# First minima and exponents of a cross-attention step on half banks, and transposes regrouped to follow them

## The chip, the cores and the metric

The kernel runs on one core of a Trainium2 chip. The metric is device time in microseconds (us) of one execution; of several executions the median is given. The profiler's span (first to last instruction) is a little shorter than the device time of the same execution. Engines are named as in the profile: PE (TensorE, matmuls), PEld (its weight loads), DVE (VectorE), ACT (ScalarE), POOL (GpSimd), SP (SyncE, which issues DMAs here).

## The reference

One block of a perceiver: cross attention from 32 queries to 257 context rows for each of 128 batches (16 heads of 8 channels, with a key mask), then self attention, then a feed-forward of 8 experts. Only the cross attention is touched:

```
energy = jnp.einsum('bhqd,bhkd->bhqk', Q, K) * scale
energy = jnp.where(m == 0, jnp.asarray(-1000000000.0, dtype=energy.dtype), energy)
attn = jax.nn.softmax(energy, axis=-1)
out = jnp.einsum('bhqk,bhkd->bhqd', attn, V)
```

The kernel computes energies with the sign turned, so the softmax's maximum is a minimum here, and the exponent takes `scale=-1.0`. The 257th key is treated apart, after the loop; the loop sees 256 keys (`KEYS`).

## The kernel before

A **step** p handles a pair of batches (e = 0 and 1); there are 64 steps (`NP`). In a step the 16 heads form four groups g = 0 to 3 of four heads. The energies of group g for both batches fill one PSUM bank: `EB[:, g, 0:256]` is batch e = 0, `EB[:, g, 256:512]` is e = 1, so a half bank is one batch of one group. Steps 0 to 7 and 60 to 63 are written out, steps 8 to 59 are 13 passes of a hardware loop over four steps each (`step_range`, L451); in the loop the addresses and the values waited for lie in registers.

Each engine has its own hand-written order inside a step, held together by semaphores:

- PE (`step`, L1122): `energies(p)`, four mask matmuls and eight energy matmuls, first e = 0 of all groups, then e = 1; `attend(p-2)`; `turn(p-1, 3)`; `keys(p+2)`; `turn(p, 0)`; `values(p+1)`; `turn(p, 1)`; `turn(p, 2)`. A `turn` transposes 128x512 exponents, four matmuls, into bank 7 (even) or bank 1 (odd).
- DVE (`step`, L1562): `key_minimum` 0 and 1 (a reduce of a whole bank to two columns, one for each batch), `evac_out(p-2)`, `key_minimum` 2 and 3, then `evac_turned` of (p-1, 3), (p, 0) and (p, 1), which copy transposed exponents from PSUM to `PT`, then `turn_context(p+3)`.
- ACT (`step`, L644): `evac_k(p+1)`, `evac_values(p)`, `evac_third(p-1)` (the copy of the third transposed unit), then eight `exponents`, two batches for each group, from PSUM to `PR` with sums to `STAT`.
- POOL spreads queries over heads (`queries_by_head`), makes the masks and adds the heads' outputs, a step or more ahead or behind.

Waits that matter: the first minimum waits for `pe_s`, which the last energy matmul of a step counts up. Exponents of group g wait for `dve_min`, the minimum of that group. `turn` waits for its two exponents (`act_exp`), and for its bank: `turn(p, 1)` until `evac_turned(p-1, 3)` has emptied bank 1, `turn(p, 2)` until `evac_turned(p, 0)` has emptied bank 7 (`ev_t`). The next `energies` wait until all eight exponents of the step have read the banks (`act_exp`, 8p).

Of the kernel before, what the change touches and what calls it, by code (L numbers as in the profile page):

```python
# [72 lines left out]
def perceiver_block(nc, x, ctx_in, mask, Wq, bq, Wk, bk, Wv, bv, Wo, bo,  # L73
# [6 lines left out]
    KC = (S2 - 1) // P  # L80
# [7 lines left out]
    KEYS = KC * P  # L88
# [3 lines left out]
    with ExitStack() as ctx:  # L92
# [7 lines left out]
        EB = ctx.enter_context(nc.psum_tensor("energy", [P, NG, 512], F32))  # L100
        banks67 = [ctx.enter_context(nc.psum_tensor(f"bank{i}", [P, 512], F32)) for i in (6, 7)]
        psum = [banks01[0][:, :], banks01[1][:, :]] + [EB[:, k, :] for k in range(NG)] \
# [44 lines left out]
        STAT = sb("STAT", [P, NT, BT, 2, NG])  # L147
# [23 lines left out]
        def sbc(name, shape, dt=F32):  # L171
            return cross.enter_context(nc.sbuf_tensor(name, shape, dt))
# [15 lines left out]
        VT = sbc("VT", [P, 4, 2 * KEYS])  # L188
        QB = sbc("QB", [P, 2, BT, 4, SQ])
        PR = sbc("PR", [P, BT, NG, KEYS])  # L190
        PT = sbc("PT", [P, 2, 2, NG, KEYS])
        cross.close()


# [247 lines left out]
        def wait_reuse(eng, s, v):  # L442

            if not (isinstance(v, int) and v <= 0):
                eng.wait_ge(s, v)

        def pair(i, r):

            return 4 * i + r, r % 4, 2 * i + r // 2

        def step_range(eng, step):  # L451

            for p in range(8):
                step(p // 4, p % 4)
            with eng.Fori(2, NP // 4 - 1) as i:
                for r in range(4):
                    step(i, r)
            for p in range(NP - 4, NP):
                step(p // 4, p % 4)
# [26 lines left out]
        def tr(o, i, n=P):  # L486
            return nc.tensor.transpose(o, i, ident[0:n, 0:n])  # L487
# [82 lines left out]
        def _(act):  # L570
# [43 lines left out]
            def evac_k(i, r):  # L614
                p, k, t = pair(i, r)
                act.wait_ge(pe_k, p + 1)
                wait_reuse(act, pe_s, p - 1)
                nc.scalar.activation(KS[:, k % 2, :], psum[0][:, :], ACT.Identity, bias=bias[:, 1:2])\  # L618
                    .then_inc(ev_k, 1)

# [3 lines left out]
                wait_reuse(act, pe_o, 2 * p - 6)  # L624
                nc.scalar.activation(VT[:, k, :], psum[6], ACT.Copy).then_inc(ev_w, 1)

            def exponents(i, r, g):
                p, k, t = pair(i, r)
                act.wait_ge(dve_min, 4 * p + (g + 1))
                for e in range(2):  # L630
                    b = 2 * (k % 2) + e
                    nc.scalar.activation(PR[:, b, g, :], EB[:, g, e * KEYS:(e + 1) * KEYS], ACT.Exp,  # L632
                                         bias=STAT[:, bass.ds(t, 1), b, 1, g:g + 1].rearrange("p a g -> p (a g)"),
                                         scale=-1.0,
                                         accum_out=STAT[:, bass.ds(t, 1), b, 0, g:g + 1]
                                         .rearrange("p a g -> p (a g)")).then_inc(act_exp, 1)

            def evac_third(i, r):
                p, k, t = pair(i, r)
                act.wait_ge(pe_t, 4 * p + 3)  # L640
                nc.scalar.activation(PT[:, k % 2, :, 2, :], psum[7].rearrange("p (e k) -> p e k", e=2), ACT.Copy)\
                    .then_inc(ev_u, 1)

            def step(i, r):  # L644
                p, k, t = pair(i, r)
                start = isinstance(p, int)
                if not (start and not 1 <= p < NP - 1):
                    evac_k(i, r + 1)
                if not (start and p < 1):
                    evac_values(i, r)  # L650
                    evac_third(i, r - 1)
                for g in range(NG):
                    exponents(i, r, g)


            evac_x(NT // 4 - 1, 1)
# [151 lines left out]
        def _(pool):  # L808
# [15 lines left out]

            def queries_by_head(t, k, first):
                if not first:
                    pool.wait_ge(pe_s, 2 * t - 2)
                nc.gpsimd.tensor_tensor(  # L828
                    QB[:, k, :, :, :],
                    QT[:, bass.ds(t * P, P)].rearrange("p (b a q) -> p b a q", b=BT, a=1).broadcast_to([P, BT, 4, SQ]),  # L830
                    headmask[:, :].rearrange("p (a h c) -> p a h c", a=1, c=1).broadcast_to([P, BT, 4, SQ]),
                    ALU.mult).then_inc(pool_q, 1)
# [188 lines left out]
        def _(pe):  # L1021
# [40 lines left out]
            def energies(i, r):  # L1062
                p, k, t = pair(i, r)
                pe.wait_ge(pool_m, p + 1)
                wait_reuse(pe, act_exp, 8 * p)
                for g in range(NG):
                    rows = slice(32 * g, 32 * g + 32)
                    mm(EB[:, g, :], SEL_Q[rows, :], MZ[rows, k, :, :].rearrange("p e k -> p (e k)"), stop=False)
                pe.wait_ge(ev_k, p + 1)
                if k % 2 == 0:  # L1070
                    pe.wait_ge(pool_q, t + 1)
                for e in range(2):
                    for g in range(NG):
                        rows = slice(32 * g, 32 * g + 32)
                        cols = slice(e * KEYS, (e + 1) * KEYS)
                        last = mm(EB[:, g, cols],
                                  QB[rows, (k // 2) % 2, 2 * (k % 2) + e, :, :].rearrange("p h q -> p (h q)"),
                                  KS[rows, k % 2, cols], start=False)
                last.then_inc(pe_s, 1)

            def turn(i, r, g):
                p, k, t = pair(i, r)
                pe.wait_ge(act_exp, 8 * p + (2 * g + 2))
                if g:
                    wait_reuse(pe, ev_t, 3 * p + g - 1)
                else:
                    wait_reuse(pe, ev_u, p)
                for e in range(2):
                    for j in range(KC):
                        col = (e * KC + j) * P  # L1090
                        last = tr(psum[1 if g % 2 else 7][:, col:col + P],
                                  PR[:, 2 * (k % 2) + e, g, j * P:(j + 1) * P])
                last.then_inc(pe_t, 1)

            def attend(i, r):
                p, k, t = pair(i, r)
                pe.wait_ge(ev_t, 3 * p + 3)
                pe.wait_ge(ev_u, p + 1)
                pe.wait_ge(ev_w, min(p + 3, NP) if isinstance(p, int) else p + 3)
                wait_reuse(pe, ev_o, p)  # L1100
                for e in range(2):
                    b = 2 * (k % 2) + e
                    for j in range(KC):
                        for g in range(NG):
                            c = (e * KC + j) * P + 32 * g
                            last = mm(psum[6][32 * g:32 * g + 32, b * P:(b + 1) * P], VT[:, k, c:c + 32],
                                      PT[:, k % 2, e, g, j * P:(j + 1) * P], start=(j == 0), stop=(j == KC - 1))
                    last.then_inc(pe_o, 1)

            def last_energies(half):  # L1110
# [338 lines left out]
        def _(dve):  # L1449
# [87 lines left out]
            turn_context(0, 1)  # L1537


            def key_minimum(i, r, g):  # L1540
                p, k, t = pair(i, r)
                b = 2 * (k % 2)
                if g == 0:
                    dve.wait_ge(pe_s, p + 1)
                V.tensor_reduce(STAT[:, bass.ds(t, 1), b:b + 2, 1, g:g + 1].rearrange("p a b g -> p (a b g)"),  # L1545
                                EB[:, g, :].rearrange("p (e k) -> p e k", e=2), AX_X, ALU.min).then_inc(dve_min, 1)

            def evac_out(i, r):
                q, k, t = pair(i, r)
# [3 lines left out]
                half = slice((k % 2) * 2 * P, (k % 2) * 2 * P + 2 * P)  # L1553
                V.tensor_copy(OC[:, (k // 2) % 2, half], psum[6][:, half]).then_inc(ev_o, 1)  # L1554

            def evac_turned(i, r, g):
                p, k, t = pair(i, r)
                dve.wait_ge(pe_t, 4 * p + (g + 1))
                V.tensor_copy(PT[:, k % 2, :, g, :], psum[1 if g % 2 else 7].rearrange("p (e k) -> p e k", e=2))\  # L1559
                    .then_inc(ev_t, 1)  # L1560

            def step(i, r):  # L1562
                p, k, t = pair(i, r)
                start = isinstance(p, int)
                last = start and p >= NP
                if not last:
                    key_minimum(i, r, 0)
                    key_minimum(i, r, 1)
                if not (start and p < 2):
                    evac_out(i, r - 2)  # L1570
                if not last:
                    key_minimum(i, r, 2)
                    key_minimum(i, r, 3)
                if not (start and p < 1):
                    evac_turned(i, r - 1, 3)
                if not last:
                    evac_turned(i, r, 0)
                    evac_turned(i, r, 1)
                if not (start and p + 3 >= NP):
                    turn_context(i, r + 3)  # L1580
# [319 lines left out]
```

## Time and profile before

| | |
|---|---|
| median of three runs | 743.39 us (743.17 to 743.88) |
| the profiled execution | 742.37 us, its span 740.6 us |
| PE busy in the span | 679.9 us, 92% |
| DVE busy | 589.6 us, 80% |
| ACT busy | 501.1 us, 68% |
| first `energies` to the last, steps 0 to 63 | from 33.1 to 421.0 us |

The steps fill more than half the span. An engine's busy time doesn't say what sets the length of a step; for that the starts of the instructions of one step are laid side by side, engine by engine, and each start is compared with the end of what it waited for. A timeline row gives the start, the time from the first start to the last end of so many equal instructions (x2), and in brackets the idle time ahead of it with what ended it. Equal instructions overlap by their last part, so two reduces of 0.68 us take 1.28 us. PE's ends are modelled, its starts are recorded.

### The profile page before, as it was taken

The page shows a single profiled execution, that of the slowest core. Times are in us where ns is not written, and L with a number is a line of the kernel's source. Part 1 is how long each engine was busy: PE and PEld are TensorE (multiplying, and loading weights), DVE is VectorE, ACT ScalarE, POOL GpSimd, SP SyncE. Part 2 cuts the span into 40 slices and gives each one's busy share as a digit, 9 for nine tenths or more (in the row PEclk, how much of TensorE's full clock was granted, in tenths as well). Part 3 has the DMA queues.
Part 4 walks back from the last instruction along what each step waited for, and adds up shares of the span by engine and source line. Part 5 has one row for each costly group of instructions (what it writes and reads, how often), then busy time and mean ns, then how long its engine had stood idle before and what let it go on. Part 6 is the DMA issues. An engine that isn't in the chain of part 4 may idle for free.

```text
span 740.6 us, 29051 instructions
## 1 busy us (share of the span) xinstructions
PE 679.9 (92%) x9915; PEld 529.4 (71%) x9915; DVE 589.6 (80%) x1398; ACT 501.1 (68%) x1563; POOL 416.8 (56%) x439
## 2 busy tenths in 40 slices
PE   3899999999999999999999966799999859999994
PEld 2477777777777777777777746677777638888894
DVE  6488888888888888888888768498888866779484
ACT  2688888888888888888888834355555444545551
POOL 4775545464545646455455269377777658207375
PEclk9999999999999999999999979599999959999997
DMA  7433444444444444444446364000000020003621
GB/s 173 94 80 77 90 85 94 91 90 87 87 92 92 91 91 90 88 91 95 87 85 116 50 183 125 2 4 5 1 0 2 3 72 1 1 2 108 221 85 41
DMA packets 186527, 55.06 MB, mean 74 GB/s; under 512 B 146708, under 2 KB 184856, under 8 KB 186466
## 3 DMA queue, kind: packets, MB, share of 16 engines
q1 hardware_dynamic: 183344, 49.88, 31.7%
q0 software_dynamic: 1824, 3.96, 1.6%
q8 instruction: 40, 0.66, 0.4%
q10 hardware_dynamic: 1298, 0.40, 0.3%
q14 instruction: 21, 0.17, 0.1%
HBM read 44.51 MB, written 8.83 MB: 72 GB/s over the span
## 4 chain that ended last, share of the span: by engine, by line
PE 84%; DVE 5%; POOL 4%; ACT 3%; issue 2%; DMA 1%; POOLq 0%; ACTq 0%; DVEq 0%
PE bank L484 38%; PE energy L484 23%; PE bank L487 22%; ACT PR L632 1%; POOL SX L931 1%; POOL xn L822 1%; POOL TQ L923 1%; DMA X<-in_x 1%; DVE stats L1502 1%; PE energy L487 1%; POOL COEF L916 0%; POOL out L1014 0%; DVE stats L1640 0%; DVE STAT L1545 0%; DVE SX L1681 0%
## 5 line engine op out<-in xcount | busy, mean ns | idle before, releaser
L632 ACT ACTIVATE PR<-energy,STAT 128x256 f32<-128x256 f32 x512 | 234.3, 483 | 54.6 <-DVE STAT L1545 54.6
L1545 DVE TENSOR_REDUCE STAT<-energy 128x512 f32 (+1 forms) x256 | 164.4, 685 | 45.5 <-PE energy L484 45.5
L487 PE MATMUL bank<-ident,PR 128*128 128x128 f32 x1024 | 159.0, 281 | 1.5 <-ACT PR L632 1.5
L487 PEld LDWEIGHTS bank<-ident,PR 128*128 128x128 f32 x1024 | 111.5, 141 | 61.1 <-ACT PR L632 32.4
L1559 DVE COPY PT<-bank 128x512 f32<-128x512 f32 x192 | 126.3, 685 | 11.9 <-PE bank L487 8.9
L828 POOL TENSOR_TENSOR QB<-QT,headmask 128x512 f32<-128x512 f32 x32 | 33.3, 1039 | 163.3 <-DMA MK<-in_mask_BxSxS_ik 99.2
L632 ACT ACTIVATION_READ_ACCUMULATOR PR<-energy,STAT (+1 forms) x512 | 110.7, 216 | 0.0
L835 POOL TENSOR_SCALAR MZ<-MK 128x512 bf16<-128x512 int32 x64 | 94.1, 1487 | 5.3 <-DMA MK<-in_mask_BxSxS_ik 5.3
L484 PEld LDWEIGHTS bank<-PT,VT 128*32 128x32 f32 x2048 | 53.1, 109 | 23.0 <-issue 22.4
L484 PE MATMUL bank<-PT,VT 128*32 128x128 f32 x2048 | 69.2, 275 | 0.2
L484 PE MATMUL bank<-wv_s,CT 128*128 128x128 f32 x512 | 67.8, 275 | 0.4 <-issue 0.4
L484 PE MATMUL energy<-KS,QB 32*128 32x256 f32 x1024 | 66.2, 374 | 0.0
L484 PE MATMUL bank<-CT,wk_s 128*128 128x512 f32 x128 | 65.6, 594 | 0.0
L484 PEld LDWEIGHTS bank<-wv_s,CT 128*128 128x128 f32 x512 | 62.4, 192 | 1.0 <-issue 1.0
L733 ACT ACTIVATE SX<-SX 128x512 f32<-128x512 f32 x32 | 20.2, 632 | 52.7 <-DVE SX L1681 52.7
L484 PEld LDWEIGHTS energy<-KS,QB 32*128 32x128 f32 x1024 | 48.9, 184 | 3.0
L484 PE MATMUL energy<-w_s,TQ 128*128 128x128 f32 x384 | 48.2, 278 | 1.2 <-ACT TQ L774 1.0
L484 PEld LDWEIGHTS energy<-w_s,TQ 128*128 128x128 f32 x384 | 45.7, 192 | 4.0 <-ACT TQ L774 1.9
L967 POOL TENSOR_TENSOR SX<-SX,sinv 128x512 f32<-128x512 f32 x32 | 33.5, 1047 | 25.4 <-DVE sinv L1691 25.4
L1518 DVE STREAM_TRANSPOSE CT<-CX 128x512 f32<-128x512 f32 x64 | 44.9, 702 | 2.8 <-PE bank L484 2.8
L618 ACT ACTIVATE KS<-bank,bias 128x512 f32<-128x512 f32 x64 | 46.3, 723 | 0.0
L841 POOL TENSOR_TENSOR OC<-OC,headmask 128x512 f32<-128x512 f32 x32 | 33.3, 1040 | 21.5 <-DVE OC L1554 21.5
(266 smaller groups left out, 1336.8 us busy)
## 6 DMA issues: line engine op xcount, KB each, us to landing
CX<-in_ctx SPq DMA_DIRECT2D x512, 32.0 KB, 2.6
MK<-in_mask_BxSxS_ik SPq DMA_DIRECT2D x128, 128.0 KB
rows_in<-fill SPq DMA_DIRECT2D x1, 3483.0 KB, 19.5
X<-in_x SPq DMA_DIRECT2D x4, 512.0 KB, 7.5
VLT<-v_last SPq DMA_DIRECT2D x4, 512.0 KB, 9.8
PAY<-rows_in SPq DMA_DIRECT2D x2, 903.0 KB, 7.8
PAY<-X SPq DMA_DIRECT2D x1, 1280.0 KB, 6.7
w_s<-in_L_ffn_W SPq DMA_DIRECT2D x1, 1024.0 KB, 5.4
```

The costliest lines, as they stand in the source:

```text
L484: return nc.tensor.matmul(o, l, r, start=start, stop=stop, skip_group_check=True)
L487: return nc.tensor.transpose(o, i, ident[0:n, 0:n])
L618: nc.scalar.activation(KS[:, k % 2, :], psum[0][:, :], ACT.Identity, bias=bias[:, 1:2])\
L632: nc.scalar.activation(PR[:, b, g, :], EB[:, g, e * KEYS:(e + 1) * KEYS], ACT.Exp, bias=STAT[:, bass.ds(t, 1), b, 1, g:g + 1].rearrange("p ...
L733: nc.scalar.activation(SX[:, j, :, :], SX[:, j, :, :], ACT.Exp, scale=SCALE).then_inc(a_ex, 1)
L828: nc.gpsimd.tensor_tensor(QB[:, k, :, :, :], QT[:, bass.ds(t * P, P)].rearrange("p (b a q) -> p b a q", b=BT, a=1).broadcast_to([P, BT, 4, ...
L835: nc.gpsimd.tensor_scalar(MZ[:, k, :, :], MK[:, k, :, :], 0.0, None, ALU.is_equal).then_inc(pool_m, 1)
L841: nc.gpsimd.tensor_tensor(own, own, headmask[:, :].rearrange("p (a h c) -> p a h c", a=1, c=1).broadcast_to([P, BT, 4, SQ]), ALU.mult).the ...
L967: nc.gpsimd.tensor_tensor(SX[:, j, :, :], SX[:, j, :, :], sinv[:, j, :].rearrange("p (n a) -> p n a", a=1).broadcast_to([P, 16, SQ]), ALU. ...
L1518: V.transpose(CT[:, k % 2, :], CX[:, k, :, :, :].rearrange("p e n i -> p (e n i)")).then_inc(ev_l, 1)
L1545: V.tensor_reduce(STAT[:, bass.ds(t, 1), b:b + 2, 1, g:g + 1].rearrange("p a b g -> p (a b g)"), EB[:, g, :].rearrange("p (e k) -> p e k", ...
L1559: V.tensor_copy(PT[:, k % 2, :, g, :], psum[1 if g % 2 else 7].rearrange("p (e k) -> p e k", e=2))\
```

## The change

The step's instructions on DVE and ACT are cut and ordered anew. Groups 0 and 1 no longer have their minima taken over whole banks: `first_minimum` takes the half banks of e = 0 of group 0 and then of group 1, `pair_minimum` takes whole banks of groups 2 and 3 as before, and `second_minimum` takes the halves of e = 1 of groups 0 and 1 in one instruction, after the second exponent of the step is done. Exponents are taken by `UNITS` of two half banks: (e, g) = (0,0), (0,1); then (0,2), (1,2); then (0,3), (1,3); then (1,0), (1,1). A unit is also what a `turn` transposes and what is copied to one place of `PT`, so `PT` has its units where it had groups, and `attend` finds a half by `PLACE`. `pe_s` is counted up twice in a step: after e = 1 of group 0, on which the first half bank waits, and after the last matmul, on which the second waits. All other waits for `pe_s` have their numbers doubled, and the five minima of a step count `dve_min` by five.

```diff
-            def exponents(i, r, g):
+            def exponents(i, r, u):
                 p, k, t = pair(i, r)
-                act.wait_ge(dve_min, 4 * p + (g + 1))
-                for e in range(2):
+                for n, (e, g) in enumerate(UNITS[u]):
+                    if u == 0:
+                        act.wait_ge(dve_min, 5 * p + (n + 1))
+                    elif n == 0:
+                        act.wait_ge(dve_min, 5 * p + (u + 2))
...
-                last.then_inc(pe_s, 1)
+                        if e == 1 and g in (0, NG - 1):
+                            last.then_inc(pe_s, 1)
...
+            def first_minimum(i, r, g):
+                p, k, t = pair(i, r)
+                dve.wait_ge(pe_s, 2 * p + (g + 1))
+                V.tensor_reduce(STAT[:, bass.ds(t, 1), 2 * (k % 2), 1, g:g + 1].rearrange("p a g -> p (a g)"),
+                                EB[:, g, 0:KEYS], AX_X, ALU.min).then_inc(dve_min, 1)
...
+            def second_minimum(i, r):
+                p, k, t = pair(i, r)
+                dve.wait_ge(act_exp, 8 * p + 2)
+                V.tensor_reduce(STAT[:, bass.ds(t, 1), 2 * (k % 2) + 1, 1, 0:2].rearrange("p a g -> p (a g)"),
+                                EB[:, 0:2, KEYS:2 * KEYS], AX_X, ALU.min).then_inc(dve_min, 1)
...
-                    key_minimum(i, r, 0)
-                    key_minimum(i, r, 1)
+                    first_minimum(i, r, 0)
+                    first_minimum(i, r, 1)
+                    pair_minimum(i, r, 2)
                 if not (start and p < 2):
                     evac_out(i, r - 2)
                 if not last:
-                    key_minimum(i, r, 2)
-                    key_minimum(i, r, 3)
+                    pair_minimum(i, r, 3)
+                    second_minimum(i, r)
```

DVE in a step that is written out, before: from the first minimum to the second of three copies of transposed units (`OC` is `evac_out`, `PT` are `evac_turned`, bank 1 for (p-1, 3) and bank 7 for (p, 0)).

```order
L1545 TENSOR_REDUCE STAT<-energy 128x2 [waits pe_s]
L1545 TENSOR_REDUCE STAT<-energy 128x2
L1554 COPY OC<-bank6 128x256 [waits pool_o,pe_o]
L1545 TENSOR_REDUCE STAT<-energy 128x2 x2
L1559 COPY PT<-bank1 128x2x256 [waits pe_t]
L1559 COPY PT<-bank7 128x2x256 [waits pe_t]
```

And of the change:

```order
L1551 TENSOR_REDUCE STAT<-energy 128x1 [waits pe_s] x2
L1557 TENSOR_REDUCE STAT<-energy 128x2
L1572 COPY OC<-bank6 128x256 [waits pool_o,pe_o]
L1557 TENSOR_REDUCE STAT<-energy 128x2
L1563 TENSOR_REDUCE STAT<-energy 128x2 [waits act_exp]
L1577 COPY PT<-bank1 128x512 [waits pe_t]
L1577 COPY PT<-bank7 128x512 [waits pe_t]
```

There are five reduces where there were four, the first two write one column each, the copy `OC` has three of them ahead instead of two, and the last of them, waiting for `act_exp`, stands ahead of the copies `PT`.

ACT in a loop step, from the wait for the first minimum to that for the next group's, before (an ISA row computes an address in a register, and holds the wait):

```order
L632 ISA [waits dve_min]
L632 ACTIVATE PR,STAT<-energy,STAT 128x256
L632 ISA
L632 ACTIVATE PR,STAT<-energy,STAT 128x256
L629 REGISTER_ALU
L632 ISA [waits dve_min]
```

And of the change:

```order
L638 ISA [waits dve_min]
L638 ACTIVATE PR,STAT<-energy,STAT 128x256
L634 REGISTER_ALU
L638 ISA [waits dve_min]
L638 ACTIVATE PR,STAT<-energy,STAT 128x256
L636 REGISTER_ALU
```

The second exponent has a wait of its own, with two rows that prepare it. On PE the order of the rows is the same; only what the transposes read, and the second count on `pe_s`, are new.

## Rows read from the trace of the kernel before

**Rows 1.** Steps 8 to 59: us; PE, PEld, DVE, ACT, POOL busy; clock, DMA share, GB/s.

```profile
81.00:402.00 321.00, 320.56 (x4064) 239.10 (x4062) 277.18 (x470) 276.02 (x991) 166.27 (x163) 1.00 0.46 89
```

**Rows 2.** Who waited for whom, same stretch: us in total, times, longest.

```profile
PEld energy L484 <- ACT PR L632: 11.1, 51, 0.3
...
PEld bank L487 <- DVE PT L1559: 9.1, 51, 0.2
```

**Rows 3.** Timeline of PEld, two loop steps: start, us, instruction, idle before.

```profile
253.96 0.10 PEld L484 LDWEIGHTS energy<-MZ,SEL_Q 32*128 32x128 bf16 x4 [0.19 <-ACT PR L632]
...
259.50 0.42 PEld L487 LDWEIGHTS bank<-ident,PR 128*128 128x128 f32 x4 [0.18 <-DVE PT L1559]
260.17 0.10 PEld L484 LDWEIGHTS energy<-MZ,SEL_Q 32*128 32x128 bf16 x4 [0.25 <-ACT PR L632]
...
265.69 0.42 PEld L487 LDWEIGHTS bank<-ident,PR 128*128 128x128 f32 x4 [0.18 <-DVE PT L1559]
266.30 0.10 PEld L484 LDWEIGHTS energy<-MZ,SEL_Q 32*128 32x128 bf16 x4 [0.19 <-ACT PR L632]
```

**Rows 4.** Timeline of ACT, the same two steps: exponents and accumulator reads.

```profile
256.37 0.47 ACT L632 ACTIVATE PR<-energy,STAT 128x256 f32<-128x256 f32 x1 [0.90 <-DVE STAT L1545]
...
262.49 0.47 ACT L632 ACTIVATE PR<-energy,STAT 128x256 f32<-128x256 f32 x1 [0.82 <-DVE STAT L1545]
...
265.65 0.51 ACT L632 ACTIVATE PR<-energy,STAT 128x256 f32<-128x256 f32 x1
...
266.00 0.24 ACT L632 ACTIVATION_READ_ACCUMULATOR PR<-energy,STAT  x1
```

**Rows 5.** Timeline of DVE, the same two steps.

```profile
255.44 1.29 DVE L1545 TENSOR_REDUCE STAT<-energy 128x512 f32 x2 [0.67 <-PE energy L484]
...
258.17 1.28 DVE L1559 COPY PT<-bank 128x512 f32<-128x512 f32 x2
...
261.62 1.29 DVE L1545 TENSOR_REDUCE STAT<-energy 128x512 f32 x2 [0.71 <-PE energy L484]
262.83 0.41 DVE L1554 COPY OC<-bank 128x256 f32<-128x256 f32 x1
263.16 1.28 DVE L1545 TENSOR_REDUCE STAT<-energy 128x512 f32 x2
264.35 1.28 DVE L1559 COPY PT<-bank 128x512 f32<-128x512 f32 x2
```

**Rows 6.** Timeline of PEld, step 4, which is written out.

```profile
57.13 0.10 PEld L484 LDWEIGHTS energy<-MZ,SEL_Q 32*128 32x128 bf16 x4 [0.17 <-issue]
...
62.60 0.42 PEld L487 LDWEIGHTS bank<-ident,PR 128*128 128x128 f32 x4 [0.18 <-ACT PR L632]
63.19 0.10 PEld L484 LDWEIGHTS energy<-MZ,SEL_Q 32*128 32x128 bf16 x4 [0.17 <-issue]
```

**Rows 7.** The same step on DVE.

```profile
58.47 1.29 DVE L1545 TENSOR_REDUCE STAT<-energy 128x2 f32<-128x512 f32 x2 [0.52 <-PE energy L484]
...
61.20 1.28 DVE L1559 COPY PT<-bank 128x512 f32<-128x512 f32 x2
```

**Rows 8.** Timeline of PE, the energies of a loop step, and their last round.

```profile
260.40 1.03 PE L484 MATMUL energy<-KS,QB 32*128 32x256 f32 x16
...
261.05 0.38 PE L484 MATMUL energy<-KS,QB 32*128 32x256 f32 x4
```

**Rows 9.** Groups by line, loop steps: count, busy us, mean ns, idle before.

```profile
L484 PE MATMUL energy<-KS,QB 32*128 32x256 f32 x784 | 50.6, 374 | 0.0
...
L1554 DVE COPY OC<-bank 128x256 f32<-128x256 f32 x49 | 20.3, 415 | 0.0
```

**Rows 10.** The chain that ended last, step 1 and the start of step 2: start, us, what.

```profile
39.09 1.30 PE energy L484 x20
...
41.14 3.76 ACT PR L632 x15
...
45.04 1.27 PE energy L484 x20
```

More of the change, by code:

```diff
@@ L190, in perceiver_block @@
         PR = sbc("PR", [P, BT, NG, KEYS])
-        PT = sbc("PT", [P, 2, 2, NG, KEYS])
+        PT = sbc("PT", [P, 2, 4, 2, KEYS])
         cross.close()
@@ L449, in pair @@
             return 4 * i + r, r % 4, 2 * i + r // 2
+        UNITS = [[(0, 0), (0, 1)], [(0, 2), (1, 2)], [(0, 3), (1, 3)], [(1, 0), (1, 1)]]
+        PLACE = {eg: (u, n) for u, unit in enumerate(UNITS) for n, eg in enumerate(unit)}
         def step_range(eng, step):
@@ L616, in evac_k @@
                 act.wait_ge(pe_k, p + 1)
-                wait_reuse(act, pe_s, p - 1)
+                wait_reuse(act, pe_s, 2 * p - 2)
                 nc.scalar.activation(KS[:, k % 2, :], psum[0][:, :], ACT.Identity, bias=bias[:, 1:2])\
@@ L640, in evac_third @@
                 act.wait_ge(pe_t, 4 * p + 3)
-                nc.scalar.activation(PT[:, k % 2, :, 2, :], psum[7].rearrange("p (e k) -> p e k", e=2), ACT.Copy)\
+                nc.scalar.activation(PT[:, k % 2, 2, :, :], psum[7].rearrange("p (n k) -> p n k", n=2), ACT.Copy)\
                     .then_inc(ev_u, 1)
@@ L651, in step @@
                     evac_third(i, r - 1)
-                for g in range(NG):
-                    exponents(i, r, g)
+                for u in range(4):
+                    exponents(i, r, u)
             evac_x(NT // 4 - 1, 1)
@@ L826, in queries_by_head @@
                 if not first:
-                    pool.wait_ge(pe_s, 2 * t - 2)
+                    pool.wait_ge(pe_s, 4 * t - 4)
                 nc.gpsimd.tensor_tensor(
@@ L1078, in energies, with turn @@
                                   KS[rows, k % 2, cols], start=False)
-                last.then_inc(pe_s, 1)
-            def turn(i, r, g):
+                        if e == 1 and g in (0, NG - 1):
+                            last.then_inc(pe_s, 1)
+            def turn(i, r, u):
                 p, k, t = pair(i, r)
-                pe.wait_ge(act_exp, 8 * p + (2 * g + 2))
-                if g:
-                    wait_reuse(pe, ev_t, 3 * p + g - 1)
+                pe.wait_ge(act_exp, 8 * p + (2 * u + 2))
+                if u:
+                    wait_reuse(pe, ev_t, 3 * p + u - 1)
                 else:
                     wait_reuse(pe, ev_u, p)
-                for e in range(2):
+                for n, (e, g) in enumerate(UNITS[u]):
                     for j in range(KC):
-                        col = (e * KC + j) * P
-                        last = tr(psum[1 if g % 2 else 7][:, col:col + P],
+                        col = (n * KC + j) * P
+                        last = tr(psum[1 if u % 2 else 7][:, col:col + P],
                                   PR[:, 2 * (k % 2) + e, g, j * P:(j + 1) * P])
@@ L1106, in attend @@
                             last = mm(psum[6][32 * g:32 * g + 32, b * P:(b + 1) * P], VT[:, k, c:c + 32],
-                                      PT[:, k % 2, e, g, j * P:(j + 1) * P], start=(j == 0), stop=(j == KC - 1))
+                                      PT[:, k % 2, PLACE[e, g][0], PLACE[e, g][1], j * P:(j + 1) * P],
+                                      start=(j == 0), stop=(j == KC - 1))
                     last.then_inc(pe_o, 1)
@@ L1537, in _, with pair_minimum @@
             turn_context(0, 1)
-            def key_minimum(i, r, g):
+            def first_minimum(i, r, g):
[3 more added lines that the diff above has]
+                                EB[:, g, 0:KEYS], AX_X, ALU.min).then_inc(dve_min, 1)
+            def pair_minimum(i, r, g):
                 p, k, t = pair(i, r)
                 b = 2 * (k % 2)
-                if g == 0:
-                    dve.wait_ge(pe_s, p + 1)
                 V.tensor_reduce(STAT[:, bass.ds(t, 1), b:b + 2, 1, g:g + 1].rearrange("p a b g -> p (a b g)"),
                                 EB[:, g, :].rearrange("p (e k) -> p e k", e=2), AX_X, ALU.min).then_inc(dve_min, 1)
+            def second_minimum(i, r):
[3 more added lines that the diff above has]
+                                EB[:, 0:2, KEYS:2 * KEYS], AX_X, ALU.min).then_inc(dve_min, 1)
             def evac_out(i, r):
@@ L1554, in evac_out, with evac_turned @@
                 V.tensor_copy(OC[:, (k // 2) % 2, half], psum[6][:, half]).then_inc(ev_o, 1)
-            def evac_turned(i, r, g):
+            def evac_turned(i, r, u):
                 p, k, t = pair(i, r)
-                dve.wait_ge(pe_t, 4 * p + (g + 1))
-                V.tensor_copy(PT[:, k % 2, :, g, :], psum[1 if g % 2 else 7].rearrange("p (e k) -> p e k", e=2))\
+                dve.wait_ge(pe_t, 4 * p + (u + 1))
+                V.tensor_copy(PT[:, k % 2, u, :, :], psum[1 if u % 2 else 7].rearrange("p (n k) -> p n k", n=2))\
                     .then_inc(ev_t, 1)
```

## The prediction

> **What bounds the kernel now.** I read the views in this order: busy time by stage, who waited for whom, then the timelines of one looped step side by side, and a written-out step beside it. In the looped steps PE is busy 320.56 of 321 us at a granted clock of 1.00, the upper of its two levels (2.4 GHz) [rows 1]. Its ends are modelled, so that doesn't prove PE to be the limit: its weight loads sit idle ahead of each step's first energies until ACT's exponents are done, 11.1 us in 51 steps [rows 2]. So I time one step by three chains, from the first weight load of `energies` (253.96, then 260.17, then 266.30 [rows 3]). Two steps take 12.34 us, 6.17 each.
>
> *Through ACT.* In the step from 260.17 the first minimum starts at 261.62, which is 1.45 later [rows 5]; the first exponent at 262.49, 0.87 later; the last at 265.65, 3.16 later (seven spacings of 0.45); its accumulator read ends at 266.00 + 0.24 = 266.24, 0.59 later [rows 4]; energies follow at 266.30, 0.06 later. The sum is 6.13, the whole step. In the step before, 1.48 and 0.93 (255.44, 256.37) stand for 1.45 and 0.87, and its 6.21 is filled too. ACT is the limit.
>
> *Through DVE.* `turn(p, 2)` waits for the copy that empties bank 7, the second of the two copies at 258.17 and 264.35. These end at 259.45 and 265.63, both 4.01 after the first minimum [rows 5]; the turn's weight load starts at 259.50 and 265.69 [rows 3], 0.05 and 0.06 later, as soon after its releaser as energies after ACT. From there to the next energies is 0.67 and 0.61, but ACT still holds those; in step 4, where the loads ahead of energies name "issue" and not ACT, it is 63.19 - 62.60 = 0.59 [rows 6]. The chain is 1.48 + 4.01 + 0.05 + 0.59 = 6.13 in one step, 1.45 + 4.01 + 0.06 + 0.59 = 6.11 in the other: 6.12 on average, only 0.05 under ACT's 6.17. This is what the argument rests on.
>
> *PE by itself.* Step 4 takes 63.19 - 57.13 = 6.06 [rows 6]. There the copy ends at 61.20 + 1.28 = 62.48 [rows 7] and the turn follows only 0.12 later, so DVE doesn't hold it: 6.06 is about what PE needs.
>
> **The change part by part.** *The first minimum on a half bank.* A reduce of 512 elements takes 1.29 - 0.60 = 0.69 (two start 0.60 apart: (262.83 - 261.62) / 2 [rows 5]). The trace has no reduce of 256 elements; the nearest row is the copy of 128x256 out of PSUM, 0.415 [rows 9]. So the first exponent can start 0.27 earlier, 0.60 after the first minimum instead of 0.87.
>
> *The count on `pe_s` after group 0.* It could let the first minimum start before all energies are done. But the last four energy matmuls, one for each group, all lie within 261.05 to 261.43, 0.38 for four [rows 8] of 0.374 each [rows 9]: group 0 ends with the others, to 0.01. I take nothing for it.
>
> *The order of exponents.* Their number and size stay. DVE's starts after the first minimum: 0.33 for the second half bank (the copy of 128x256 is followed 263.16 - 262.83 = 0.33 later [rows 5]), 0.66 for group 2, 1.26 for `evac_out`, 1.59 for group 3, 2.19 for `second_minimum`. ACT wakes 0.87 - 0.69 = 0.18 after a minimum's end. The second exponent's minimum is usable at 0.33 + 0.415 + 0.18 = 0.93, ACT is ready at 1.05: no wait. Group 2 is usable at 0.66 + 0.68 + 0.18 = 1.52, ACT ready at 1.50: 0.02 lost. Group 3: 1.59 + 0.86 = 2.45 against 2.42: 0.03 lost. The fifth minimum: 2.19 + 0.86 = 3.05 against 3.35. The chain through ACT falls by 0.27 - 0.05 = 0.22, to 5.95. It isn't the limit any more.
>
> *A fifth reduce on DVE.* Two half banks cost 2 x 0.33, the bank they replace cost 0.60: all behind them on DVE moves by 0.06, `evac_out`, both copies and so the two turns that need their banks. The lower bound is 0 (as many elements are read, by one more instruction, so a gain is excluded); the upper is 2 x 0.415 - 0.69 = 0.14, if the next instruction doesn't overlap the end of a half reduce, or the registers that two waits need are late. I take 0.06, since the copy of the same size shows it in the same place. The chain through DVE becomes 6.12 + 0.06 = 6.18.
>
> Beside that row stands a rule that speaks against the change. The Trainium skill, "Perfetto Trace Analysis", section "Optimizing Scalar/DVE Operations", puts about 125 ns of engine time on every DVE instruction that works on PSUM. The spacings of 0.33 and 0.60 here contain 0.06 [rows 5]. By the page's figure, an estimate, the chain would be 6.24 and the time about 747.
>
> *The added waits.* `second_minimum` waits for the second exponent, which is read out at 0.60 + 0.45 + 0.6 = 1.65 after the first minimum, while DVE comes to it at 2.19. Queued behind it are the copies to `PT` and `turn_context`, and the turns and the next keys wait for those; there is 0.54 to spare. The second half bank's wait for `pe_s` is met 0.01 after the first. ACT's later work (`evac_k`, `evac_values`, `evac_third`) starts 0.2 earlier and stays off the path. On POOL and SP nothing moves: `queries_by_head` waits for the same step's last energies.
>
> *Regrouped transposes, `PT` and `PLACE`.* The same number of matmuls and copies of the same size. `turn(p, 0)` can load sooner, but stands behind `keys` on PE. Nothing.
>
> **The sum.** A looped step is set by the longest of 5.95 (ACT), 6.06 (PE) and 6.18 (DVE): 6.18 instead of 6.17, with 52 of them 0.5 us more. The gain of 0.22 on ACT is not cashed, because DVE was only 0.05 behind and moves the other way. In the written-out steps the chain through DVE is 1.34 + 4.01 + 0.05 + 0.59 = 5.99 [rows 6, 7], 6.05 after, still no more than PE's 6.06: no change. Step 1 takes 45.04 - 39.09 = 5.95 with fifteen ACT pieces on the chain that ended last [rows 10], and step 0 has no more to do; there `attend` and `evac_out` are still missing on PE and DVE, so ACT's 0.2 counts in both, 0.4 together. Against the profiled execution: 742.37 + 0.5 - 0.4 = 742.5. Its time stands 1.0 under the median 743.39, so I forecast 743.5.
>
> **The rivals.** *Slower: the split costs DVE more.* Same place, a higher price. At the upper bound 0.14 the step is 6.26, 0.08 x 52 = 4.2 more than the forecast: 747.7. For it: looped instructions compute addresses and wait values in registers, and the minimum in the loop starts 1.45 to 1.48 after energies against 1.34 written out [rows 3, 5, 6, 7]. Against it: the copy at 0.33 spacing also has such instructions around it. It decides from about 0.09 on, where the step is 6.20 or 6.21 and the total 1.5 us above the median.
>
> The Trainium skill's 125 ns (the page and section named above) would put the time inside this rival, at the 747 given there.
>
> *Faster, little: the fifth reduce is nearly free.* At 0 the chain through DVE stays 6.12, the step gains 0.05: 743.4 - 2.6 - 0.4 = 740.4.
>
> *Faster: the first minimum really starts ahead.* A round of energies is (1.03 - 0.38) / 3 = 0.22 [rows 8]. If group 0 counted a round before group 3, the chain through DVE would fall to 5.96 and PE's 6.06 would bound: 0.11 x 52 = 5.7, with the first steps 6.1, so 737.3. Against it speaks that the four last matmuls lie side by side [rows 8]; for it only that ends are modelled. The same time results if the copy doesn't hold the turn at all and its 0.05 is PE's own.
>
> The same page and section of the Trainium skill say that where Vector and Scalar aren't saturated but cause bubbles on other engines, breaking instructions up may let work complete sooner. By that rule the time would be the 737.3 of this rival; the trace has the bubble ahead of energies [rows 2], but also a second one nearly as long behind DVE.
>
> **How the numbers follow.** About 0.2% (1.5 us) is what a measurement of this kernel can tell from no change. The forecast has 0.48, the slower rival 0.27, the nearly free reduce 0.11, the early minimum 0.14. So faster is 0.25, same 0.48, slower 0.27. The range runs from 740.0, just past the free reduce, to 748.0, past the upper bound of the split; it leaves out the early minimum. The forecast by itself would be 742 to 745.
>
> **What would show it.** Right, if in a looped step the first two reduces take about 0.41 and start 0.33 apart, the first exponent starts about 0.6 after the first, the wait ahead of energies names "issue" instead of ACT, the last turn's load stands 0.05 behind the end of its copy, that end is 4.07 after the first minimum, and the step takes 6.18. Wrong, if a step takes 6.06 to 6.12 (PE bounds, or the reduce was free), if the second reduce starts later than 0.4 after the first, or if the first minimum comes earlier than 1.4 after energies.

## The result, and the profile after

The changed kernel takes 740.49 us, the median of 20 runs (738.51 to 745.14), against 743.68 of the kernel before (20 runs, 740.53 to 748.0). The ratio is 0.9968, with a 95% interval of 0.9955 to 0.9982: by the ratio 2.4 us faster (1.3 to 3.3). The two medians by themselves lie 3.2 apart, inside that interval. The time lies in the predicted range, but on the side that was given 0.25: the forecast was no change.

The profiled execution of the changed kernel took 743.89 us, its span is 742.1, more than the 740.6 of the one before. Single executions scatter by that much, so the two spans aren't compared; the steps inside them are. The page, busy time by engine and two groups by line (busy us, mean ns, idle time before):

```profile
PE 680.5 (92%) x9915; PEld 530.3 (71%) x9915; DVE 593.6 (80%) x1462; ACT 502.8 (68%) x1563; POOL 416.9 (56%) x439
...
L1557 DVE TENSOR_REDUCE STAT<-energy 128x512 f32 (+1 forms) x128 | 87.2, 682 | 0.0
L1551 DVE TENSOR_REDUCE STAT<-energy 128x256 f32 (+1 forms) x128 | 48.4, 420 | 39.6 <-PE energy L487 39.6
```

A half bank's reduce takes 0.42 us, as the copy of the same size did [rows 9]. Who waited for whom, looped steps of the changed kernel (us in total, times, longest):

```profile
PEld bank L490 <- DVE PT L1577: 9.4, 53, 0.2
PEld energy L487 <- issue: 9.0, 53, 0.2
```

The wait of energies for ACT [rows 2] is gone, the wait for DVE's copy has stayed. Timeline of PEld, two loop steps of the changed kernel (start, us, instruction, idle before), to be read beside [rows 3]:

```profile
277.57 0.10 PEld L487 LDWEIGHTS energy<-MZ,SEL_Q 32*128 32x128 bf16 x4 [0.17 <-issue]
...
283.13 0.42 PEld L490 LDWEIGHTS bank<-ident,PR 128*128 128x128 f32 x4 [0.18 <-DVE PT L1577]
283.71 0.10 PEld L487 LDWEIGHTS energy<-MZ,SEL_Q 32*128 32x128 bf16 x4 [0.17 <-issue]
...
289.83 0.10 PEld L487 LDWEIGHTS energy<-MZ,SEL_Q 32*128 32x128 bf16 x4 [0.17 <-issue]
```

The steps take 6.14 and 6.12 where they took 6.21 and 6.13. The same steps on DVE, beside [rows 5], and then the first exponent on ACT, beside [rows 4]:

```profile
279.00 0.76 DVE L1551 TENSOR_REDUCE STAT<-energy 128x256 f32 x2 [0.60 <-PE energy L487]
279.67 0.68 DVE L1557 TENSOR_REDUCE STAT<-energy 128x512 f32 x1
280.27 0.41 DVE L1572 COPY OC<-bank 128x256 f32<-128x256 f32 x1
280.60 0.68 DVE L1557 TENSOR_REDUCE STAT<-energy 128x512 f32 x1
281.20 0.68 DVE L1563 TENSOR_REDUCE STAT<-energy 128x512 f32 x1
281.80 1.28 DVE L1577 COPY PT<-bank 128x512 f32<-128x512 f32 x2
...
285.12 0.76 DVE L1551 TENSOR_REDUCE STAT<-energy 128x256 f32 x2 [0.58 <-PE energy L487]
```

```profile
279.66 0.47 ACT L638 ACTIVATE PR<-energy,STAT 128x256 f32<-128x256 f32 x1 [0.88 <-DVE STAT L1551]
...
283.17 0.24 ACT L638 ACTIVATION_READ_ACCUMULATOR PR<-energy,STAT  x1
```

Inside the step nearly everything stands where the prediction put it. The first exponent starts 0.66 after the first minimum (279.66 - 279.00; 0.60 in the next step). ACT is done at 283.41, 0.30 ahead of the next energies. The second copy ends at 283.08, 4.08 after the first minimum, and the turn's load follows 0.05 behind. What the prediction did not have is the first row: the first minimum starts 1.43 and 1.41 after the energies' first weight load (279.00 - 277.57, 285.12 - 283.71), where it was 1.48 and 1.45 [rows 3, 5].

The mean of the steps 8 to 58, from the first weight load of step 8 to that of step 59, is 6.134 after (81.21 to 394.05) and 6.165 before (81.35 to 395.77): 1.6 us in 51 steps. Steps 0 and 1 give 0.5 more. Here are the first weight loads of energies of steps 0, 1 and 2, in the kernel before and then in the changed one:

```profile
33.12 0.10 PEld L484 LDWEIGHTS energy<-MZ,SEL_Q 32*128 32x128 bf16 x4 [0.76 <-ACT QT L596]
39.05 0.13 PEld L484 LDWEIGHTS energy<-MZ,SEL_Q 32*128 32x128 bf16 x4 [0.55 <-POOL MZ L835]
45.01 0.13 PEld L484 LDWEIGHTS energy<-MZ,SEL_Q 32*128 32x128 bf16 x4 [0.38 <-issue]
```

```profile
33.41 0.10 PEld L487 LDWEIGHTS energy<-MZ,SEL_Q 32*128 32x128 bf16 x4 [0.76 <-ACT QT L599]
39.05 0.13 PEld L487 LDWEIGHTS energy<-MZ,SEL_Q 32*128 32x128 bf16 x4 [0.56 <-issue]
44.80 0.10 PEld L487 LDWEIGHTS energy<-MZ,SEL_Q 32*128 32x128 bf16 x4 [0.17 <-issue]
```

They took 5.93 and 5.96 before, 5.64 and 5.75 after. From the start of step 0 to that of step 62 the changed kernel needs 2.1 us less (378.89 against 380.96), which is the measured gain within its interval.

### The profile page after: what moved, and what is told of

It is laid out like the page before. It is cut to its first block, busy times and chain, and to the rows that moved or that the text cites. A ratio compares the mean times of both kernels' runs of the same rounds, so it can differ in the third digit from the quotient of the medians.

```text
span 742.1 us, 29362 instructions
## 1 busy us (share of the span) xinstructions
PE 680.5 (92%) x9915; PEld 530.3 (71%) x9915; DVE 593.6 (80%) x1462; ACT 502.8 (68%) x1563; POOL 416.9 (56%) x439
## 4 chain that ended last, share of the span: by engine, by line
PE 85%; DVE 6%; POOL 4%; issue 2%; ACT 2%; DMA 1%; POOLq 0%; DVEq 0%; ACTq 0%
PE bank L487 39%; PE energy L487 23%; PE bank L490 22%; POOL SX L937 1%; POOL xn L828 1%; POOL TQ L929 1%; DMA X<-in_x 1%; DVE stats L1510 1%; PE energy L490 1%; ACT PR L638 1%; POOL COEF L922 0%; POOL out L1020 0%; DVE QKR L1761 0%; DVE stats L1659 0%; DVE mv L1473 0%
## 5 line engine op out<-in xcount | busy, mean ns | idle before, releaser
L638 ACT ACTIVATION_READ_ACCUMULATOR PR<-energy,STAT (+1 forms) x512 | 105.7, 206 | 0.0
L1557 DVE TENSOR_REDUCE STAT<-energy 128x512 f32 (+1 forms) x128 | 87.2, 682 | 0.0
L1551 DVE TENSOR_REDUCE STAT<-energy 128x256 f32 (+1 forms) x128 | 48.4, 420 | 39.6 <-PE energy L487 39.6
```

The source lines that it names most:

```text
L1551: V.tensor_reduce(STAT[:, bass.ds(t, 1), 2 * (k % 2), 1, g:g + 1].rearrange("p a g -> p (a g)"), EB[:, g, 0:KEYS], AX_X, ALU.min).then_inc ...
```

## The experiments

**Theory 1: the early count.** The first minimum starts 0.05 sooner because the count after group 0 reaches DVE sooner than the count after group 3 did, and since the chain through DVE sets the step, that is the gain. The half banks' gain on ACT isn't cashed. **Theory 2: the half banks.** The gain comes from the earlier exponents, or because the fifth reduce costs less than thought; the start of the first minimum is a side effect. The runs took the count away, put it alone into the kernel before, changed its place and number, and changed the number of reduces.

**The count taken away (e1).** In the changed kernel both first minima wait for the second count.

```diff
-                dve.wait_ge(pe_s, 2 * p + (g + 1))
+                dve.wait_ge(pe_s, 2 * p + 2)
```

> The changed kernel, but both first half-bank minima wait for the last energy matmul's count. Theory 1 (the gain of the change is the early count: the first minimum starts 0.05 us earlier after energies, and the chain through DVE, five reduces long, sets the step): the first minimum starts again 1.45 to 1.48 us after energies in the loop and 1.34 written out, the looped step takes 6.17 to 6.19 us instead of 6.13, and the time is that of the kernel before, within 1 us (its first two steps still save 0.5). Theory 2 (the gain is the exponents that start on a half bank, and the chain through DVE doesn't set the step): the step stays at 6.13 us and the time 2.4 us under the kernel before.

Measured: 745.82 us against 743.83 of the kernel before, ratio 1.0023 (1.0006 to 1.0041). Without the early count the change is slower than before, and by more than the 1 us that was expected at most. Two loop steps on PEld, then the first minimum between them on DVE:

```profile
282.98 0.10 PEld L487 LDWEIGHTS energy<-MZ,SEL_Q 32*128 32x128 bf16 x4 [0.19 <-issue]
...
289.20 0.10 PEld L487 LDWEIGHTS energy<-MZ,SEL_Q 32*128 32x128 bf16 x4 [0.17 <-issue]
...
295.40 0.10 PEld L487 LDWEIGHTS energy<-MZ,SEL_Q 32*128 32x128 bf16 x4 [0.17 <-issue]
```

```profile
284.49 0.76 DVE L1551 TENSOR_REDUCE STAT<-energy 128x256 f32 x2 [0.70 <-PE energy L487]
```

The first minimum starts 1.51 after energies, later than in the kernel before; the steps take 6.22 and 6.20, and no load of energies waits for ACT. That is the step that the prediction had forecast (6.18), and 0.03 more: the first minimum now waits for a count that has another ahead of it.

**The early count alone (e2).** The kernel before, with its four whole banks and its order; only the count after group 0 is added, and the first minimum waits for it (the second for the last count; the other waits for `pe_s` are doubled).

```diff
-                last.then_inc(pe_s, 1)
+                        if e == 1 and g in (0, NG - 1):
+                            last.then_inc(pe_s, 1)
...
-                if g == 0:
-                    dve.wait_ge(pe_s, p + 1)
+                if g < 2:
+                    dve.wait_ge(pe_s, 2 * p + (g + 1))
```

> The kernel before with the early count alone: whole-bank minima and units as before, but the first minimum waits for a count after group 0's last energy matmul and the second for the last one. Theory 1: all that hangs on the first minimum comes 0.05 us earlier, the chain through ACT falls from 6.165 to 6.12 us, that through DVE to 6.07, so the looped step takes 6.12 us and the time falls by about 2.4 us, as much as with the whole change. Theory 2: without half banks the exponents start as late as before relative to the minimum, the step stays within 0.01 of 6.165 us and the time within 0.5 us of the kernel before.

Measured: 741.72 us against 743.83, ratio 0.9969 (0.9947 to 0.9992). One edit of a few lines gives what the whole change gives. Its loop steps on PEld, and one first minimum:

```profile
277.87 0.10 PEld L484 LDWEIGHTS energy<-MZ,SEL_Q 32*128 32x128 bf16 x4 [0.19 <-ACT PR L632]
...
284.03 0.10 PEld L484 LDWEIGHTS energy<-MZ,SEL_Q 32*128 32x128 bf16 x4 [0.25 <-ACT PR L632]
...
290.11 0.10 PEld L484 LDWEIGHTS energy<-MZ,SEL_Q 32*128 32x128 bf16 x4 [0.19 <-ACT PR L632]
```

```profile
279.30 1.29 DVE L1546 TENSOR_REDUCE STAT<-energy 128x512 f32 x2 [0.59 <-PE energy L484]
```

ACT still holds the energies, as in [rows 3], in steps of 6.16 and 6.08: the chain through ACT hangs on the first minimum too, and has moved by the same 0.05. In the written-out steps this kernel takes 6.00, less than the 6.06 that the prediction took for PE's own need:

```profile
64.14 0.10 PEld L484 LDWEIGHTS energy<-MZ,SEL_Q 32*128 32x128 bf16 x4 [0.17 <-issue]
...
70.14 0.10 PEld L484 LDWEIGHTS energy<-MZ,SEL_Q 32*128 32x128 bf16 x4 [0.17 <-issue]
```

**Another reduce more (e4).** In the changed kernel the second minimum is cut into its two half banks; six reduces in place of five, none of them moved.

```diff
-                V.tensor_reduce(STAT[:, bass.ds(t, 1), 2 * (k % 2) + 1, 1, 0:2].rearrange("p a g -> p (a g)"),
-                                EB[:, 0:2, KEYS:2 * KEYS], AX_X, ALU.min).then_inc(dve_min, 1)
+                for g in range(2):
+                    last = V.tensor_reduce(
+                        STAT[:, bass.ds(t, 1), 2 * (k % 2) + 1, 1, g:g + 1].rearrange("p a g -> p (a g)"),
+                        EB[:, g, KEYS:2 * KEYS], AX_X, ALU.min)
+                last.then_inc(dve_min, 1)
```

> The changed kernel with the last minimum cut into two half-bank reduces, so one reduce more on DVE ahead of the copies and nothing else changed. Theory 1: the end of the copy that frees bank 7 moves by 0.06 us, the looped step takes 6.19 us instead of 6.13, the time is about 3 us over the change's and 0.5 to 1 us over the kernel before. Theory 2: the step stays at 6.13 us.

Measured: 745.02 us against 743.83, ratio 1.0011 (0.9993 to 1.0029). Two loop steps on PEld, then the reduces and copies of the first on DVE:

```profile
283.22 0.10 PEld L487 LDWEIGHTS energy<-MZ,SEL_Q 32*128 32x128 bf16 x4 [0.17 <-issue]
...
289.43 0.10 PEld L487 LDWEIGHTS energy<-MZ,SEL_Q 32*128 32x128 bf16 x4 [0.17 <-issue]
...
295.61 0.10 PEld L487 LDWEIGHTS energy<-MZ,SEL_Q 32*128 32x128 bf16 x4 [0.17 <-issue]
```

```profile
284.65 0.76 DVE L1551 TENSOR_REDUCE STAT<-energy 128x256 f32 x2 [0.60 <-PE energy L487]
...
286.85 0.74 DVE L1564 TENSOR_REDUCE STAT<-energy 128x256 f32 x2
287.51 1.28 DVE L1580 COPY PT<-bank 128x512 f32<-128x512 f32 x2
```

The copies start 0.66 behind the two half reduces instead of 0.60 behind the one, and the steps grow by as much, to 6.21 and 6.18. (In the first pass of the loop five steps of this execution stalled for 2.7 us together; no other pass shows it, and the step's mean of 6.195 leaves them out.) So one more reduce costs 0.06 to 0.07, and DVE is the limit in the changed kernel: a cost put there and nowhere else comes out in full.

**One reduce fewer (e3).** Four reduces, as before the change: the half (0, 0) first, the banks of groups 2 and 3, then the three halves that are left of groups 0 and 1 in one instruction of 768 elements. `UNITS` and the layout of `STAT` follow.

```diff
-        UNITS = [[(0, 0), (0, 1)], [(0, 2), (1, 2)], [(0, 3), (1, 3)], [(1, 0), (1, 1)]]
+        UNITS = [[(0, 0), (0, 2)], [(1, 2), (0, 3)], [(1, 3), (1, 0)], [(0, 1), (1, 1)]]
...
-                    first_minimum(i, r, 0)
-                    first_minimum(i, r, 1)
+                    first_minimum(i, r)
                     pair_minimum(i, r, 2)
```

> The changed kernel with four reduces instead of five: a half bank (batch 0 of group 0), whole banks of groups 2 and 3, then the remaining three halves of groups 0 and 1 in one reduce; the sums' tile is laid out so that these three are neighbours, and exponents and transposing units follow this order. Theory 1: the chain through DVE is 0.06 us shorter than the change's, 6.07 us, and PE's own 6.06 to 6.08 is reached; ACT loses 0.15 us at its second exponent, which its chain (6.0) can bear; looped step 6.07 us, about 5 us under the kernel before. Theory 2: nothing gained over the change, since DVE doesn't set the step, 6.13 us or more by the later second exponent.

Measured: 741.56 us against 743.83, ratio 0.998 (0.9959 to 1.0001), an interval that still holds no change. Looped steps take 6.113 on average, where 6.07 was expected, and written-out ones 6.127, more than the 6.054 of the kernel before. DVE in a loop step, and the `attend` of the same step on PE:

```profile
279.52 0.42 DVE L1549 TENSOR_REDUCE STAT<-energy 128x256 f32 x1 [0.61 <-PE energy L488]
279.86 0.68 DVE L1556 TENSOR_REDUCE STAT<-energy 128x512 f32 x1
280.54 0.42 DVE L1572 COPY OC<-bank 128x256 f32<-128x256 f32 x1
```

```profile
279.30 1.08 PE L488 MATMUL bank<-PT,VT 128*32 128x128 f32 x32
```

The copy `OC` starts 0.68 behind the reduce and not 0.60, though nothing else stands between: it reads what `attend` writes, and with only two reduces ahead of it comes to it too soon (`attend`'s last matmul is modelled to end at 280.38, 0.16 ahead). In each of the written-out steps 2 to 7 `OC` starts 0.34 after the recorded start of that matmul, in steps 2 to 5 without any wait for POOL in the program; so `attend` holds it, not POOL. In the kernel before the two reduces ahead of `OC` were 0.26 longer. The saved reduce was turned into a new wait.

**The same with the copy later (e5).** `evac_out` stands behind the third reduce instead of the second (the edit is shown against e3).

```diff
+                    pair_minimum(i, r, 3)
                 if not (start and p < 2):
                     evac_out(i, r - 2)
                 if not last:
-                    pair_minimum(i, r, 3)
                     second_minimum(i, r)
```

> The kernel with three halves in the last reduce, and evac_out moved behind group 3's minimum, so that it no longer meets attend's end (there it waited 0.11 us in half of the steps). Theory 1 (the chain through DVE sets the step): the copies to PT come 0.11 us earlier after the first minimum in those steps, the looped step takes 6.06 to 6.08 us instead of 6.11, the time is 4 to 5 us under the kernel before. Rival (PE's own work sets the step by now, at 6.11): no change from 6.11 us, 2.5 us under the kernel before.

Measured, four runs: 735.84 us (735.63 to 736.22) against 741.98 of the kernel before on the same chip, ratio 0.9914 (0.9896 to 0.9932). It beats both kernels, by more than was expected. DVE in a loop step, and the step's ends on PEld:

```profile
276.66 0.42 DVE L1549 TENSOR_REDUCE STAT<-energy 128x256 f32 x1 [0.61 <-PE energy L488]
277.00 1.28 DVE L1556 TENSOR_REDUCE STAT<-energy 128x512 f32 x2
278.19 0.41 DVE L1572 COPY OC<-bank 128x256 f32<-128x256 f32 x1
278.52 0.95 DVE L1562 TENSOR_REDUCE STAT<-energy 128x768 f32 x1
279.39 1.28 DVE L1577 COPY PT<-bank 128x512 f32<-128x512 f32 x2
```

```profile
275.22 0.10 PEld L488 LDWEIGHTS energy<-MZ,SEL_Q 32*128 32x128 bf16 x4 [0.17 <-ACT PR L637]
...
281.31 0.10 PEld L488 LDWEIGHTS energy<-MZ,SEL_Q 32*128 32x128 bf16 x4 [0.17 <-ACT PR L637]
```

The copies start 2.73 after the first minimum, where the changed kernel has 2.80 (281.80 - 279.00): the fifth reduce's 0.07 is back. The step takes 6.09 and the next one 6.05 (6.068 on average), written-out ones 6.00, steps 0 to 62 together 5.9 us less than before. The loads ahead of energies name ACT again. But they stand 0.17 idle, as they do where they name "issue", and the sum through DVE fills the step: in the means of steps 8 to 58 the first minimum starts 1.418 after energies, the second copy ends 4.009 later, the turn's load follows 0.053 behind and the next energies 0.588 behind that, together 6.068. So DVE's chain is the limit still.

**The place and the number of the counts (e6, e7).** Theory 1 left open why the count after group 0 lands sooner, when the last matmuls of the four groups start together [rows 8]. In e6 the early count stands after group 2; in e7 every group counts, and both first minima wait for the fourth count (the other waits for `pe_s` are doubled once more). Both edits are shown against the changed kernel.

```diff
-                        if e == 1 and g in (0, NG - 1):
+                        if e == 1 and g in (2, NG - 1):
```

```diff
-                        if e == 1 and g in (0, NG - 1):
+                        if e == 1:
...
-                dve.wait_ge(pe_s, 2 * p + (g + 1))
+                dve.wait_ge(pe_s, 4 * p + 4)
```

> The changed kernel with its early count after group 2's last energy matmul instead of group 0's, one matmul ahead of the last. If the 0.05 us that the early count gives is the order in which the four last matmuls end, most of it goes: the first minimum starts 0.03 us or more later after energies than in the change (1.32 us or more where 1.29 in the written-out steps). If it is a cost of the last matmul's or of the second count alone, the first minimum starts within 0.01 us of the change's 1.29.

> The changed kernel with four counts instead of two, one after each group's last energy matmul, and both first minima waiting for the fourth. With two counts and a wait for the second (late count) the first minimum started 1.364 us after energies in the written-out steps, with one count and a wait for it (kernel before) 1.339. If each count adds about 0.025 us, it starts at 1.41 here; if only the presence of an early count matters, at 1.36.

Measured, one run each: 741.64 us for e6 and 751.39 for e7, against 741.98 before. What they tell is read from the steps and not from these single times. Step 5, which is written out, on PEld and DVE, first of e6, then of e7:

```profile
62.80 0.10 PEld L487 LDWEIGHTS energy<-MZ,SEL_Q 32*128 32x128 bf16 x4 [0.17 <-issue]
```

```profile
64.12 0.76 DVE L1551 TENSOR_REDUCE STAT<-energy 128x1 f32<-128x256 f32 x2 [0.50 <-PE energy L487]
```

```profile
64.26 0.10 PEld L487 LDWEIGHTS energy<-MZ,SEL_Q 32*128 32x128 bf16 x4 [0.17 <-issue]
```

```profile
65.68 0.76 DVE L1551 TENSOR_REDUCE STAT<-energy 128x1 f32<-128x256 f32 x2 [0.59 <-PE energy L487]
```

The first minimum comes 1.32 and 1.42 after energies. Six kernels side by side, in means over the written-out steps 3 to 7 and the looped steps 8 to 58. "Counts" says behind which groups' last matmuls a count on `pe_s` stands, and for which of them the first minimum waits.

| kernel | counts; waits for | first minimum after energies, written out | the same, loop | written-out step | loop step | steps 0 to 62 against before |
|---|---|---|---|---|---|---|
| before | 3; that one | 1.339 | 1.463 | 6.054 | 6.165 | |
| changed | 0 and 3; first | 1.290 | 1.415 | 6.068 | 6.134 | -2.1 |
| e2 | 0 and 3; first | 1.289 | 1.415 | 6.00 | 6.117 | -3.0 |
| e6 | 2 and 3; first | 1.323 | 1.448 | 6.10 | 6.165 | -0.1 |
| e1 | 0 and 3; second | 1.364 | 1.490 | 6.14 | 6.208 | +2.5 |
| e7 | 0 to 3; fourth | 1.416 | 1.539 | 6.19 | 6.255 | +5.5 |

In all six, written out and in the loop, the last energy matmul starts 0.89 after the first weight load; so what moves the first minimum comes behind the matmuls' starts. It comes later by 0.016 to 0.017 for each group that its count stands later (1.290, 1.323, 1.339 for groups 0, 2 and 3), and by 0.026 for each count ahead of the one that it waits for (1.339, 1.364, 1.416 for none, one and three ahead). And where ACT isn't the limit the loop step follows the first minimum: 1.415 + 4.077 + 0.05 + 0.59 = 6.132 in the changed kernel, 6.207 in e1, 6.165 in e6 and 6.256 in e7 by the same sum, each within 0.002 of the measured step. With 4.143 for the longer pair of e4 it is 6.198 against 6.195. Theory 1 stands; theory 2 falls with e1 and e2.

## Why the prediction was wrong

**The limit of a step: right.** Two chains 0.05 apart, through ACT and through DVE, were read from the starts of one step, and when ACT's went down, DVE's became the step. The waits after show it, and five kernels follow the sum to 0.003.

**The gain on ACT: right, and not cashed.** The first exponent came 0.66 and 0.60 after the first minimum (0.60 predicted), energies no longer waited for ACT, and none of the 0.22 was seen in the looped steps. It counted in steps 0 and 1, which take 0.5 less. The count alone gives 0.1 of that (5.88 and 5.90 in e2, against 5.93 and 5.96 before); the rest is the 0.4 that stood in the prediction.

**The fifth reduce: right.** 0.06 was taken between bounds of 0 and 0.14; the end of the second copy moved from 4.01 to 4.08 after the first minimum, and e4 shows 0.06 to 0.07 for one more. The rule of the Trainium skill ("Perfetto Trace Analysis", section "Optimizing Scalar/DVE Operations") of about 125 ns for every DVE instruction on PSUM would have made the step 6.24; half of that is what the runs show between reduces that follow each other without a wait.

**The count on `pe_s` after group 0: the step that failed.** "I take nothing for it" rested on the last four matmuls, which lie side by side in [rows 8]. These rows have recorded starts and modelled ends, and neither says when a count arrives at DVE. It arrived 0.05 earlier in the written-out steps and 0.047 in the loop: with that, the forecast's 6.18 is 6.133, against 6.134 measured. The forecast summed to 0.1 us more than before and the change brought 2.4 less; 52 x 0.047 = 2.4 is nearly all of that difference. The rival with an early minimum had the mechanism, but priced it at a round of energies, 0.22, four times too much, so that the time fell between it and the forecast. That the time lies in the range is luck: the range left the early minimum out, and its lower end was set by the rival with a free reduce. That rival's 740.4 is nearly the measured time, but the reduce wasn't free. The prediction named a first minimum earlier than 1.4 after energies as a sign of being wrong; at 1.43 and 1.41 that sign did not show, though the start had moved from 1.48 and 1.45: it was set too coarse.

**PE by itself, 6.06: wrong too, without weight here.** In step 4 the turn follows its copy by 0.12, not 0.05, and the prediction read this as a turn that isn't held [rows 6, 7]. But in the means of the written-out steps 3 to 7 this delay is 0.116 in all nine kernels, while the first minimum moves from 1.289 to 1.416: the turn follows its copy there too. With 0.116 the chain through DVE gives 1.339 + 4.01 + 0.116 + 0.59 = 6.055, the written-out step of before (6.054), and 1.289 + 4.01 + 0.116 + 0.59 = 6.005, that of e2 (6.003). DVE held these steps as well, and PE needs no more than 6.00. In them the fifth reduce cost what the early count gained: the changed kernel's take 0.01 longer than before.

**Still open.** No run shows why the counts of matmuls that start together arrive 0.017 apart. e7 took 9.4 us more than before in its one run and only 5.5 of it lies in steps 0 to 62. Another 0.9 lies ahead of step 0, and 3.2 behind the start of step 63, a stretch that takes from 318.4 to 323.4 in the nine profiled executions (323.4 in the changed kernel); step 62 itself is 0.6 shorter. And step 62 is no measure in any of the kernels: it took from 6.34 to 8.88, because PE's weight loads for `values`, in e2 also those ahead of them, stall there without a wait that the profile shows. PEld in step 62, in the kernel before and in e2:

```profile
418.45 0.75 PEld L484 LDWEIGHTS bank<-wv_s,CT 128*128 128x128 f32 x6
419.71 0.30 PEld L484 LDWEIGHTS bank<-wv_s,CT 128*128 128x128 f32 x2 [0.51 <-issue]
```

```profile
416.23 1.07 PEld L484 LDWEIGHTS bank<-KLB,QT 128*32 128x32 f32 x117 [0.94 <-issue]
...
419.88 0.30 PEld L484 LDWEIGHTS bank<-wv_s,CT 128*128 128x128 f32 x2 [1.41 <-issue]
```

The stalls are 0.51 in the one and 0.94 and 1.41 in the other; the changed kernel has none there. They make part of the scatter of single runs, and are why the sums above end with step 62's start.

## What to carry to other kernels

Where two chains are within 1% of each other, a gain on the one is lost and a few hundredths on what both begin with are cashed in every pass: e2 got from one early count what the change got from a new order of reduces and exponents. Price the signal as well as the work, since a busy row tells nothing of when its count lands. Here an early count was worth 0.05 us to the reader that needs only the first tile, and a second count ahead of the awaited one cost 0.026. So look at the time between the producer's start and the reader's start. When an engine's work is shortened or reordered, look at each wait that its later instructions used to meet for free: e3's saved reduce was spent on `OC` until e5 moved it.

## What the runs showed of the hardware

Where several of the four last matmuls, which start within 0.01 us, count on one semaphore, each count ahead of the awaited one costs its reader 0.026 us (e1, e7), and the place of the counting matmul among the four is worth 0.016 to 0.017 a group (e6). The Trainium skill ("TensorE: Matmul & The Clock Gate", section "The cost: per-tile semaphore tail") says that such counts go one after the other, 26.3 ns each, and advises a single one after the last tile. The 26.3 agrees with the 0.026 here. That the counts queue is not shown: readers of group 0's count and of a lone one behind group 3 start 0.049 apart (1.290, 1.339), room for 0.026, and yet with both counts the reader of the later one starts at 1.364 (e1). The advice doesn't fit this kernel, since the reader of the early count gained 0.05, and the second half bank's reduce, which needs the late one, comes to it 0.33 after the first by DVE's own pace, at 1.62 after energies, when a reader of the late count could have started at 1.364 (e1). A reduce in the loop also starts later behind the same matmuls than a written-out one, 1.415 after energies against 1.290 in the changed kernel; that holds for all six kernels of the table by 0.12 to 0.13, and no run shows why.
